# Two residual sums moved into TensorE's accumulation, in a Mamba and mixture-of-experts block

### What is the reference?

```python
h = _layernorm(x) * (1 + ca) + sa
# _L0_attn_ref(h):
h = h + _mamba(_rmsnorm(h, norm1_w), ...)        # first residual; ends in out_proj
hn = _rmsnorm(h, norm2_w)
m = gelu(hn @ mlp_w1.T + mlp_b1) @ mlp_w2.T + mlp_b2
h = h + m                                        # second residual
x = x + ga * h
h = _layernorm(x) * (1 + cb) + sb
# _L0_ffn_ref(h): top-1 of 16 experts by softmax(h @ Wg), capacity 160, one MLP for each expert
x = x + gb * _L0_ffn_ref(h)
```

### What was edited?

The stream h enters each of the two projections' accumulations as one more product, with the identity as weights. The first sum is then copied out of PSUM by ScalarE (a new stage `RES_A`, in the place of VectorE's `RES_V`), and the second is read out of PSUM by VectorE's multiplication with the gate. Many entries of `AT` change too, some of them by several steps; in the third chunk, for instance, GELU0 and GELU1 and GELU2 move from step 57 to steps 56 and 57.

```diff
-    "RES_V": (16.74, 32.24, 48.66, 68.82, 79.563),
+    "RES_A": (17.49, 33.49, 49.588, 70.327, 79.115),
-    "GELU0_A": (25.196, 42.49, 57.245, 76.196, 79.429),
-    "GELU1_A": (25.392, 44.245, 57.49, 76.392, 79.49),
-    "GELU2_A": (25.588, 44.49, 57.735, 76.588, 79.551),
+    "GELU0_A": (25.196, 42.49, 56.327, 76.196, 79.461),
+    "GELU1_A": (25.392, 44.245, 56.653, 76.392, 79.519),
+    "GELU2_A": (25.588, 44.49, 57.49, 76.588, 79.576),
...
+            def residual(k):
+                act.wait_ge(S["op_mm"], 2 * (k + 1))
+                nc.scalar.activation(h[:, k % 4, 0:TILES[k], :], side[0][:, 0:width(k)].rearrange("p (t d) -> p t d", d=D), ACT.Copy
+                                     ).then_inc(S["h2_ok"], 1)
...
-            def residual(k):
-                hk = stream_of(k)
-                dve.wait_ge(S["op_mm"], 2 * (k + 1))
-                v.tensor_tensor(hk, side[0][:, 0:width(k)].rearrange("p (t d) -> p t d", d=D), hk, ALU.add
-                                ).then_inc(S["h2_ok"], 1)
...
             def stream(k):
-                v.tensor_tensor(hk, side[1][:, 0:width(k)].rearrange("p (t d) -> p t d", d=D), hk, ALU.add
-                                ).then_inc(S["f2_read"], 1)
-                dve.wait_ge(S["f2_read"], k + 1)
...
-                step(v.tensor_tensor(by_batch(hk), by_batch(hk), rows_of(k, GA), ALU.mult))
-                settle()
+                full = side[1][:, 0:width(k)].rearrange("p (t d) -> p t d", d=D)
+                v.tensor_tensor(by_batch(hk), by_batch(full), rows_of(k, GA), ALU.mult).then_inc(S["f2_read"], 1)
+                dve.wait_ge(S["f2_read"], k + 1)
...
             def out_proj(part):
                         take_side(0, "h2_ok", k + 1)
+                        mm(side[0][:, 0:width(k)], ident, h[:, k % 4, 0:TILES[k], :].rearrange("p t d -> p (t d)"), start=True, stop=False,
+                           skip_group_check=True)
...
                             ins = mm(side[0][:, t * D:(t + 1) * D], u[:, k % 2, j, t * P:(t + 1) * P], w_out[:, j, :],
-                                     start=(j == 0), stop=(j == NH - 1))
+                                     start=False, stop=(j == NH - 1), skip_group_check=True)
...
             def mlp_down(part):
                         mm(side[1][:, 0:width(k)], ones[:], b2row[:, 0:width(k)], start=True, stop=False, skip_group_check=True)
+                        mm(side[1][:, 0:width(k)], ident, h[:, k % 4, 0:TILES[k], :].rearrange("p t d -> p (t d)"), start=False, stop=False,
+                           skip_group_check=True)
```

More of the change, by code:

```diff
@@ L87 @@
-    "GELU1_A": (25.392, 44.245, 57.49, 76.392, 79.49),
-    "GELU2_A": (25.588, 44.49, 57.735, 76.588, 79.551),
[L89 to L95, removed]
-    "XM0_T": (-72.03, 0.49, 16.327, 32.327, 48.49),
-    "XM1_T": (-63.04, 2.49, 16.653, 32.653, 48.735),
-    "Z0_T": (-54.05, 3.49, 18.327, 35.327, 49.49),
@@ L99 @@
[L99 to L113, removed]
+    "LN_V": (-88.01, -44.06, -11.09, 5.24, 24.74),
+    "LNA_V": (-77.02, -33.07, 4.74, 9.74, 31.66),
+    "DELTA_P": (1.653, 11.49, 29.327, 45.327, 60.653),
+    "DU_P": (-42.49, 13.49, 29.653, 45.653, 61.49),
+    "Y_V": (15.74, 31.82, 47.82, 65.74, 79.522),
@@ new lines @@
+    "STREAM_V": (25.74, 47.66, 60.74, 79.24, 79.631),
+    "LN2A_V": (27.74, 48.74, 68.74, 79.544, 79.718),
+    "LG_V": (32.24, 53.24, 76.74, 79.565, 79.784),
+    "R_CHOOSE_V": (79.587,),
+    "R_SPLIT_V": (79.609,),
+    "R_VALUES_V": (79.653,),
+    "R_CMP_V": (79.675, 79.696, 79.762, 79.805, 79.871, 79.893),
+    "R_CHOOSE2_V": (79.827,),
+    "R_RANK_V": (79.74, 79.849, 79.936),
+    "R_SPLIT2_V": (79.915,),
+    "R_VALUES2_V": (79.958,),
+    "SQ_A": (-92.41, -6.69, 6.56, 18.653, 39.49),
@@ new lines @@
+    "RMSA_A": (-85.81, 0.49, 13.49, 28.653, 41.49),
+    "HT_A": (-72.63, 1.49, 14.49, 31.784, 49.196),
+    "SILU0_A": (-59.44, 4.49, 20.327, 36.327, 52.196),
+    "SILU1_A": (-52.85, 6.14, 20.653, 36.653, 52.392),
+    "SZ0_A": (-46.25, 6.7, 22.327, 38.327, 52.588),
+    "SZ1_A": (-39.66, 6.84, 22.653, 38.653, 52.784),
+    "DBC_A": (-33.07, 8.653, 24.735, 41.735, 55.653),
+    "DP0_A": (-26.47, 10.327, 28.327, 46.245, 61.245),
+    "DP1_A": (-19.88, 10.653, 31.196, 46.49, 61.49),
+    "SOFT_A": (-13.29, 11.49, 31.392, 46.735, 61.735),
@@ new lines @@
+    "SQ2_A": (18.327, 35.49, 49.784, 70.653, 79.173),
+    "RMS2A_A": (24.245, 40.49, 54.49, 71.49, 79.288),
+    "H2T_A": (24.49, 41.245, 55.327, 73.49, 79.346),
+    "GELU0_A": (25.196, 42.49, 56.327, 76.196, 79.461),
+    "GELU1_A": (25.392, 44.245, 56.653, 76.392, 79.519),
+    "GELU2_A": (25.588, 44.49, 57.49, 76.588, 79.576),
+    "GELU3_A": (25.784, 44.735, 59.49, 76.784, 79.634),
+    "HMT_A": (31.588, 50.49, 72.49, 79.231, 79.807),
+    "R_EXP_A": (79.404,),
+    "R_ROWS_A": (79.692,),
@@ new lines @@
+    "R_EXP2_A": (79.865,),
+    "R_ROWS2_A": (79.922,),
+    "TR_T": (-81.02, -9.09, 11.49, 29.49, 47.245),
+    "XM0_T": (-72.03, 0.49, 16.327, 32.327, 48.49),
+    "XM1_T": (-63.04, 2.327, 16.653, 32.653, 48.735),
+    "Z0_T": (-54.05, 2.653, 19.327, 34.327, 49.49),
+    "Z1_T": (-45.05, 3.49, 19.653, 34.653, 50.49),
+    "XP_T": (-36.06, 5.49, 20.327, 36.49, 52.392),
+    "DT0_T": (-27.07, 7.327, 24.327, 43.327, 58.327),
+    "DT1_T": (-18.08, 7.653, 24.653, 43.653, 58.653),
+    "OP0_T": (15.327, 31.49, 47.49, 65.327, 79.039),
@@ new lines @@
+    "OP1_T": (15.653, 31.735, 47.735, 65.653, 79.078),
+    "TR2_T": (20.653, 37.49, 52.196, 70.653, 79.196),
+    "UP0_T": (21.49, 39.49, 52.588, 74.163, 79.235),
+    "UP1_T": (23.163, 40.327, 52.784, 74.327, 79.274),
+    "UP2_T": (23.327, 40.653, 53.49, 74.49, 79.314),
+    "UP3_T": (23.49, 42.49, 55.49, 74.653, 79.353),
+    "DOWN0_T": (23.653, 44.327, 57.327, 75.327, 79.392),
+    "DOWN1_T": (23.817, 44.653, 57.653, 75.653, 79.431),
+    "TR3_T": (30.49, 48.245, 70.327, 79.118, 79.666),
+    "LG_T": (31.245, 51.49, 74.817, 79.157, 79.706),
@@ L117 @@
     "R_TR2_T": (79.941,),
[L118 to L127, removed]
+    "LN_P": (-84.87, -56.61, 1.327, 5.49, 24.49),
+    "RMS_P": (-70.74, -14.23, 7.49, 26.49, 38.49),
+    "RMS2_P": (20.49, 36.49, 48.49, 69.49, 78.49),
+    "LN2_P": (25.49, 47.49, 63.49, 77.49, 79.245),
+    "STAY_P": (44.49, 60.327, 76.49, 79.49, 79.735),
+    "BC_S": (-49.55, 11.49, 27.653, 44.49, 60.653),
+    "BASE_S": (60.327, 65.49, 79.245, 79.49, 79.735),
+    "GATE_S": (21.49, 40.327, 40.653, 61.49, 70.49),
+    "MOD_A": (-79.22,),
+    "NEGA_A": (-66.03,),
     "MOD_V": (-55.04,),
@@ L130 @@
     "MOD_T": (-90.01,),
-    "DIAG_P": (-37.19,),
-    "LNS_A": (-12.46, 0.327, 6.49, 7.49, 27.327),
-    "LN2S_A": (27.653, 49.327, 68.49, 79.061, 79.735),
+    "DIAG_P": (-28.36,),
+    "LNS_A": (6.28, 6.42, 7.49, 8.327, 30.49),
+    "LN2S_A": (27.49, 49.392, 65.49, 79.058, 79.749),
     "DEL_V": (-22.08,),
-    "MODB_S": (-59.44, 26.49, 3.49, 6.49, 10.49),
-    "XLD_S": (-79.22, -19.88, 15.49),
-    "WM_S": (8.49,),
+    "MODB_S": (-74.28, 27.327, 3.49, 6.653, 24.49),
+    "XLD_S": (-24.82, 6.327, 12.49),
+    "WM_S": (9.49,),
+    "RES_A": (17.49, 33.49, 49.588, 70.327, 79.115),
 }
@@ L820, in _ @@
                             ("R_EXP2_A", lambda k: exponentials(EARLY, NT)), ("R_ROWS2_A", lambda k: to_expert_rows(EARLY, NT)),
-                            ("LNS_A", ln_standard), ("LN2S_A", ln2_standard),
+                            ("LNS_A", ln_standard), ("LN2S_A", ln2_standard), ("RES_A", residual),
                             ("SQ_A", square_sums(0, "h_ok", "hn_tr", "rms_ss")), ("RMSA_A", scaled(0, "rms_rs", "hn_ok")),
@@ L1159, in _ @@
                             ("R_SPLIT2_V", last_split), ("R_VALUES2_V", last_values), ("LN_V", ln_stats), ("LNA_V", ln_apply),
-                            ("Y_V", y_out), ("RES_V", residual), ("STREAM_V", stream), ("LN2A_V", ln2_apply),
+                            ("Y_V", y_out), ("STREAM_V", stream), ("LN2A_V", ln2_apply),
                             ("LG_V", keep_logits))
```

### Where does the old version spend its time?

How to read it: one execution, slowest core, us unless ns; L and a number is a source line. 1 busy time by engine, 2 the same in 40 slices (tenths; PEclk the granted TensorE clock), 3 DMA queues, 4 the chain that set the end, 5 groups by cost and what they waited for, 6 DMA issues and landing times. The chain is left out here.

```text
span 407.4 us, 4179 instructions
## 1 busy us (share of the span) xinstructions
PE 311.9 (77%) x1119; PEld 167.2 (41%) x1119; DVE 318.2 (78%) x486; ACT 229.6 (56%) x504; POOL 277.5 (68%) x227
## 2 busy tenths in 40 slices
PE   2929877897968897999579789687968699608980
PEld 1514222442523442435454353343726347307970
DVE  3338997999999898998999899887656799712760
ACT  2384999498892488895378775368524410102430
POOL 2227578999798999899598995968430326730675
PEclk9968998999989998999899998898895855555995
DMA  6257668579776466565047642556100159329211
GB/s 179 105 127 205 189 169 215 158 181 208 228 169 209 156 230 196 160 157 152 23 100 194 162 135 52 151 112 134 42 0 2 30 167 362 131 101 322 83 40 32
DMA packets 39785, 58.78 MB, mean 144 GB/s; under 512 B 3692, under 2 KB 24377, under 8 KB 39506
## 3 DMA queue, kind: packets, MB, share of 16 engines
q1 hardware_dynamic: 38098, 54.31, 48.0%
q0 software_dynamic: 1664, 4.20, 2.9%
HBM read 49.03 MB, written 9.74 MB: 144 GB/s over the span
## 5 line engine op out<-in xcount | busy, mean ns | idle before, releaser
L565 POOL TENSOR_TENSOR arena<-arena 128x1024 f32<-128x1024 f32 (+1 forms) x80 | 152.4, 1925 | 13.3 <-DMA arena<-bc_rows 12.3
L1357 PE MATMUL ps<-arena,consts 128*128 128x512 f32 x256 | 128.8, 635 | 15.6 <-DVE arena L1001 15.3
L990 DVE TENSOR_TENSOR_SCAN ps<-ps,arena 128x1024 f32<-128x1024 f32 (+1 forms) x64 | 116.5, 1821 | 11.1 <-POOL arena L565 6.6
L799 ACT ACTIVATE ps<-arena,neg_a 128x510 f32<-128x510 f32 (+1 forms) x160 | 88.9, 587 | 5.8 <-DVE arena L990 5.8
L1357 PEld LDWEIGHTS ps<-arena,consts 128*128 128x128 f32 x256 | 48.1, 200 | 80.4 <-issue 46.7
L1001 DVE TENSOR_TENSOR arena<-ps,arena 128x1024 f32<-128x1024 f32 (+1 forms) x64 | 63.4, 991 | 8.5 <-PE ps L1357 3.3
L576 POOL TENSOR_TENSOR arena<-arena 128x1024 f32<-128x1024 f32 (+1 forms) x16 | 33.5, 2091 | 12.5 <-PE ps L1357 9.8
L635 ACT ACT_TABLE_LOAD x31 | 39.8, 1283 | 1.2 <-PEq L1569 0.7
L990 DVE TENSOR_TENSOR_SCAN arena<-ps,arena 128x1024 f32<-128x1024 f32 (+1 forms) x16 | 32.2, 2011 | 2.9 <-ACT ps L799 2.9
L624 POOL DMA_INDIRECT out<-arena x20 | 19.7, 983 | 21.6 <-DVE arena L1197 16.7
L796 ACT ACTIVATE ps<-consts 128x4 f32<-128x4 f32 (+1 forms) x62 | 10.5, 170 | 39.3 <-DVE arena L1001 31.2
(11 more groups left out here) (163 smaller groups left out, 451.2 us busy)
## 6 DMA issues: line engine op xcount, KB each, us to landing
arena<-bc_rows SPq DMA_DIRECT2D x48, 512.0 KB, 5.2
arena<-bc_rows SPq DMA_DIRECT2D x32, 256.0 KB, 4.8
arena<-in_w_e SPq DMA_DIRECT2D x2, 2048.0 KB, 11.2
xe_rows<-zeros SPq DMA_DIRECT2D x20, 192.5 KB, 6.0
arena<-xe_rows SPq DMA_DIRECT2D x5, 514.0 KB, 7.6
mod_b<-mod_rows SPq DMA_DIRECT2D x3, 768.0 KB, 8.3
arena<-xe_rows SPq DMA_DIRECT2D x5, 256.0 KB, 5.3
pay<-mod_rows SPq DMA_DIRECT2D x8, 128.0 KB, 5.1
```

The costliest lines, as they stand in the source:

```text
L565: nc.gpsimd.tensor_tensor(drive[:, k % DRIVES, 0:NH * w].rearrange("p (h t) -> p h t", h=NH), du[:, c % 2, :, 0:w], rows[:, k % ROWS, 0:1, ...
L799: nc.scalar.activation(to[:, :, 1:T], delta[:, c % 2, j, 0:w].rearrange("p (b t) -> p b t", t=T)[:, :, 1:T], ACT.Exp, scale=neg_a[:, j, n_ ...
L990: v.tensor_tensor_scan(to[:, 0:n], decay[k % 2][:, 0:n], drive[:, k % DRIVES, 0:n], 0.0, ALU.mult, ALU.add).then_inc(S["scanned"], 1)
L1357: ins = mm(ysum[:, a:a + CH], ident, src[:, a:a + CH], start=False, stop=(k % STEPS == STEPS - 1), skip_group_check=True)
```

### What were the times without the change?

| | |
|---|---|
| median of 3 runs | 411.1 us (408.54 to 412.03) |
| profiled execution | 409.22 us, its span 407.4 us |
| TensorE busy | 311.9 us, 77% |
| VectorE busy | 318.2 us, 78% |
| ScalarE busy | 229.6 us, 56% |
| GpSimd busy | 277.5 us, 68% |

### What was predicted before the run?

The prediction took VectorE to bound the kernel through the scan. Its terms summed as 411.1 - 4.9 + 1.0 + 0.5 + 1.0 = 408.7; as the starting median stood high, it forecast 408.0 us, range 403.5 to 411.8.

### What happened to the run time?

Change in run time: -1.4%.

| kernel | median, us | ratio to before, 95% interval |
|---|---|---|
| before (over all comparisons) | 409.0 | |
| changed | 402.47 | 0.9859 [0.9821, 0.9897] |
| changed, measured again beside the last experiment | 402.73 | 0.9835 [0.9783, 0.9886] |

The change takes off 6.5 us by the medians, 1.4 to 1.65% by the ratios. The kernel before had a median of 409.19, 408.95 and 409.04 us in three comparisons.

A forecast was written before the change was run, and what follows sets the result against it.

The forecast's parts named there:

- the starting point: Whole kernel: the sum started from 411.1 us; 408.7 became 408.0 because that median stood high among its three runs.
- VectorE's time is worth about what it was priced at: In the scan: two VectorE adds leave in each of five chunks, the fifth's pair after the scan; 4.9 us leave VectorE.
- gave back 2.5: Costs set against the 4.9 us: 1.0 and 1.0 for products in scan and end stage, 0.5 for delayed decays.
- the other moves are neutral: The remaining moves of work to new places were taken as neutral, with no term in the sum.
- the delay of decays: In the scan: ScalarE's copies and one more pair of function table loads may delay a decay by about 0.5 us.
- the pair that the forecast named: Third chunk: one more pair of function table loads on ScalarE, caused by the new places; within the 0.5 us term.
- the end stage pays about 1 us: End stage: VectorE has slack; the first product costs 0.4 us, the second about half of 1.22 us on the chain.

The follow-up runs named there:

- the last experiment: The changed kernel with every place ahead of step 16 (the start and the first chunk) put back as before: 406.58 us, ratio 0.9948 to the kernel before.

### Why was the prediction right in its direction and too small?

The kernel was forecast at 408.0 us, within 403.5 to 411.8; it took 402.5, a gain of 1.4 to 1.65% where the forecast had 0.75%. The main cause of the gain is that the two residual sums left VectorE: with both on TensorE and all other work at its old places the kernel took 404.74 us against 409.0 (ratio 0.9932), and with VectorE sums of the old sizes put back into the changed kernel it took 405.58 against 402.73. The second cause is the new places: with all of them and the sums still on VectorE it took 406.0 us (0.9963). The forecast set this second part to zero. Of the 5.5 us between forecast and result, 1.4 are the starting point, 411.1 us less 0.7, where the kernel before has a median of 409.0 over all comparisons. The other 4.1 are gain that the forecast did not have: it summed up 2.4, and 6.5 were measured.

**Held: VectorE's time is worth about what it was priced at.** The forecast took 4.9 us off VectorE, gave back 2.5, and so had 2.4 us for the sums; alone they gave 2.8 us by the ratio and 4.2 by the medians, and on top of the new places 3.3 to 3.5 by the medians. That it is VectorE's time which counts is shown by putting eight sums of the old sizes back as work nobody waits for, which cost 2.9 us by the medians and 4 to 5 by the ratios. In the trace of the sums alone, between the 17th of the scan's 80 recurrences (the second chunk's first) and the last, VectorE's busy time fell from 202.29 to 197.86 us and its idle time rose by 1.6. The one trace with the sums put back shows no loss there, so the size rests on the medians.

**Failed: that the other moves are neutral.** All the new places alone gained 1.5 us by the ratio and 3.0 by the medians, and the gain lies in those of the start and the first chunk: putting only these back took the changed kernel from 402.73 to 406.58 us (in its trace about 1.1 us are a stretch of TensorE's lower clock). In the traces the 17th recurrence starts at 71.5 to 73.8 us in the three kernels with the old early places and at 68.1 to 70.3 in the five traces with the new ones. Two parts of this can be seen. One is when TensorE's clock rises at the start, worth 1.8 to 2.1 us; it is told at the end, and the new places by themselves do not bring it about. The other lies in the first chunk, from the first to the 17th recurrence: 41.2, 41.2 and 42.5 us with the old places, 39.4 to 40.2 with the new. Of the 1.6 us between the kernel before and the changed one, 0.7 are a wait for a decay (0.91 us before, 0.17 after) and 0.8 are VectorE's own busy time (36.39 and 35.56 us). Before, ScalarE's timeline there reads:

```profile
52.85 1.28 ACT L635 ACT_TABLE_LOAD   x1
54.15 0.60 ACT L721 ACTIVATE arena<-ps 128x512 f32<-128x512 f32 x1
54.76 1.28 ACT L635 ACT_TABLE_LOAD   x1
...
61.02 1.05 ACT L753 ACTIVATE arena<-arena 128x1024 f32<-128x1024 f32 x1
62.10 1.06 ACT L755 ACTIVATE arena<-arena 128x1024 f32<-128x1024 f32 x1
...
63.16 0.85 ACT L799 ACTIVATE ps<-arena,neg_a 128x255 f32<-128x255 f32 x2
```

The second half of the silu of z stands at a step of its own, between two table loads (52.85, 54.76); later the softplus of the next chunk takes 2.1 us ahead of a decay, and VectorE's 14th recurrence starts late by 0.91 us:

```profile
64.12 1.23 DVE L990 TENSOR_TENSOR_SCAN ps<-ps,arena 128x512 f32<-128x512 f32 x1 [0.91 <-ACT ps L799]
```

In the changed kernel that silu joins other ones three steps earlier and the softplus stands a step earlier. No table load is saved in this stretch, four in both kernels: another silu now stands alone between two loads, but early in the chunk, where ScalarE waited about 1 us in each step:

```profile
36.12 1.28 ACT L635 ACT_TABLE_LOAD   x1
37.41 0.69 ACT L717 ACTIVATE arena<-ps,chan 128x512 f32<-128x512 f32 x1
38.12 1.28 ACT L635 ACT_TABLE_LOAD   x1
```

The 12th to 14th recurrences then follow every 1.92 us without a wait:

```profile
57.34 1.22 DVE L988 TENSOR_TENSOR_SCAN ps<-ps,arena 128x512 f32<-128x512 f32 x1
...
59.26 1.22 DVE L988 TENSOR_TENSOR_SCAN ps<-ps,arena 128x512 f32<-128x512 f32 x1
...
61.18 1.22 DVE L988 TENSOR_TENSOR_SCAN ps<-ps,arena 128x512 f32<-128x512 f32 x1
```

This is read from timelines; none of the early moves was tried by itself.

**Not settled: the delay of decays, which the forecast put at 0.5 us.** It is not the sums that cause it: with them alone VectorE waits 6.6 us for decays between the 17th and the 80th recurrence, 6.3 before. In the six traces with the new later places it is 8.3 to 10.5. Of the four more table loads two are at the start (13.51 and 15.31 us) and two come with the later places, the pair that the forecast named: with the early places put back there are 33. But these waits are not time lost in full. With the sums and the later places the kernel took 406.58 us (0.9948), with the sums alone 404.74 (0.9932): 4 us more of waits went with 0.7 us by the ratio and 1.8 by the medians, and the two intervals overlap. Why the traced scan of the changed kernel shows no gain in this stretch (221.10 us, 220.77 before) stays open: with the same later places it took 218.91 us in the trace with the early places put back.

**Too high: that the end stage pays about 1 us.** The forecast gave VectorE slack there, but its two sums for the last chunk stood on the chain. The first began 0.48 us after the projection's last product (302.96 to 303.44), because VectorE was at other work, and took 0.42. In the changed kernel the identity product puts 0.54 us ahead of the projection, and ScalarE's copy begins 0.04 us after it:

```profile
303.44 0.42 DVE L948 TENSOR_TENSOR h<-ps,h 128x256 f32<-128x256 f32 x1
```

```profile
297.70 0.70 PE L1295 MATMUL ps<-h,consts 128*128 128x256 f32 x2 [0.84 <-DVE arena L948]
298.24 1.05 PE L1300 MATMUL ps<-w_out,arena 128*128 128x128 f32 x8
...
299.33 0.38 ACT L677 ACTIVATE h<-ps 128x256 f32<-128x256 f32 x1 [1.01 <-PE ps L1300]
```

So from the gated output to the gate's products for the fourth chunk it is 4.16 us before and 4.31 in the changed kernel. The second product costs 1.0 us at the low clock (309.20 to 310.21) and 0.54 at the high one; the VectorE sum that went gives back 0.46. The 1.3 us that are gained between the last recurrence and the gate (12.64 and 12.50 us with the old sums, 11.30 with the new) lie ahead of the gated output, at the fourth chunk's second sum, which the forecast had among its 4.9. The sum itself is 0.7 of them; the rest differs by execution: before, VectorE waited 1.09 us for TensorE there, and with the places alone an addition took 1.76 us in place of 0.69. TensorE's products cost little elsewhere: doubling all of them gave 404.26 us against 402.73, and by the ratio nothing.

**Missed: the gate's multiplication does not wait for GpSimd any more.** Before, it read h and the gate rows both from SBUF, and once took 2.71 us instead of 0.69, as did the addition after it. VectorE and GpSimd of the kernel before, side by side:

```profile
189.85 5.09 POOL L565 TENSOR_TENSOR arena<-arena 128x1024 f32<-128x1024 f32 x2
...
190.03 2.71 DVE L960 TENSOR_TENSOR h<-h,mod_b 128x512 f32<-128x512 f32 x1
...
192.78 2.71 DVE L963 TENSOR_TENSOR pay<-h,x 128x512 f32<-128x512 f32 x1
```

Each takes 2.0 us more than usual, beside two GpSimd multiplications of 2.5 us. In the changed kernel the same multiplication reads PSUM and runs in the middle of a GpSimd instruction at its normal 0.68 us:

```profile
187.31 2.37 POOL L542 TENSOR_TENSOR arena<-arena 128x1024 f32<-128x1024 f32 x1
...
188.20 0.68 DVE L958 TENSOR_TENSOR h<-ps,mod_b 128x512 f32<-128x512 f32 x1
...
188.91 1.30 DVE L961 TENSOR_TENSOR pay<-h,x 128x512 f32<-128x512 f32 x1
```

It is never over 0.69 us in the six traces of kernels with the new sums. The addition still has two SBUF inputs and still can wait (1.30 here, up to 2.72 in the other traces), and other such instructions waited more, so what is saved in sum differs by execution; it was not measured by itself. The Trainium skill ("SBUF — State Buffer", section "SBUF: two separate sides") says that VectorE instructions with two SBUF inputs and GpSimd instructions that read SBUF exclude each other from a shared pair of ports for a whole instruction. These rows agree: 2.71 us against 0.68.

**Left open.** Which of the early moves made their part of the gain, and what brings TensorE's clock up early at the start. In the traces the first recurrence starts at 30.3, 30.6 and 31.3 us with the old early places and at 28.1, 28.3, 28.6, 29.2 and 31.0 with the new; most of the difference is the first input projection, told of below.

### What carries over to other kernels?

In this loop VectorE was busy for 88 to 94% of three stretches, and taking 4.9 us of work off it gained 2.8 to 4.2 us. Waits of the busy engine that come back are not time lost in full: 4 us more of them went with 0.7 to 1.8 us here. A retimed schedule is a change of its own and has to be priced step by step: here the forecast had it at nothing, and all the new places alone were worth 1.5 to 3.0 us. When executions spread by 1%, a single pair of traces can show a mechanism but not the size; two kernels with half of the change each gave the size.

### What did the runs show of the hardware?

TensorE's speed differed between executions at the same place. The first input projection, 16 records of 256 columns, took 5.43 us before, 5.51 with the sums alone, 5.66 with the places alone and 5.79 with the early places back, but 3.67 in both traces of the changed kernel, with the idle sums and with the doubled products. Before, then the repeated changed kernel, each in two halves:

```profile
13.20 3.71 PE L1261 MATMUL ps<-h_t,w_conv 128*128 128x256 f32 x8 [0.77 <-ACT h_t L701]
16.73 1.90 PE L1261 MATMUL ps<-h_t,w_conv 128*128 128x256 f32 x8
```

```profile
12.71 1.96 PE L1259 MATMUL ps<-h_t,w_conv 128*128 128x256 f32 x8 [0.78 <-ACT h_t L707]
14.50 1.88 PE L1259 MATMUL ps<-h_t,w_conv 128*128 128x256 f32 x8
```

The first eight records follow every 0.43 us before and every 0.21 in the changed kernel, half the speed, as at the 1.2 GHz level; the later ones are alike. That is the clock. The trace's first record of it, at 1.00 (the 2.4 GHz level), begins at 16.76 us before and at 11.79 in the repeated changed kernel, and ahead of it there is no record, which the profile's views count as 1.00. In the four traces with the long projection it begins at 16.5 to 18.2 us, in the four with the short one at 11.6 to 12.5, and where it begins inside the projection, the records go from 0.43 to 0.21 us apart. The products that TensorE runs ahead of the projection are the same in all eight, with a pause of 0.8 us behind them, and the kernel with the new places and the old sums has the long one. What sets the moment is open. The Trainium skill ("TensorE: Matmul & The Clock Gate", section "Seeing it yourself") warns that recorded clock events have been seen to be unreliable; here the records agree with the products' spacing.

In the last MLP it is the clock too: its 16 products took 3.78 us before, at a granted clock of 0.50 (the 1.2 GHz level), 3.08 in the changed kernel at a mean of 0.61, and 1.95 and 2.05 with the sums alone and the places alone, at 1.00. The clock was low from 306.9 to 317.1 us before, and with the sums alone from 303.2 to 306.6 only. The stretch from the fourth chunk's gate to the end is 102.2 and 101.9 us in the first two and 99.6 and 99.8 in the last two. So about 2 us of the time at either place, of a spread of some 5 us between executions, go with when the clock rises.
